# An eight-core state-space layer: head, loop and tail reworked, and all convolutions on VectorE

**Profile.** One profiled execution on the slowest core, in us unless ns is written; L12 is line 12 of the kernel. 1 busy time (PEld: TensorE's weight loads), 2 busy tenths in 40 slices (PEclk: granted clock), 3 DMA queues, 4 the chain that ended last, 5 costly groups with the idle time before them and its releaser, 6 DMA issues.

```text
span 131.5 us, 2609 instructions; the slowest of 8 cores (125.9 to 131.5 us)
## 1 busy us (share of the span) xinstructions
PE 113.4 (86%) x655; PEld 82.8 (63%) x655; DVE 96.1 (73%) x171; ACT 92.1 (70%) x179; POOL 86.3 (66%) x109
## 2 busy tenths in 40 slices
PE   4985779999974499299997999999999999979991
PEld 1323334443540355179886888998889888969980
DVE  0255868625999990929499999999889888985542
ACT  0040395199998069994999999999999998944000
POOL 2043357993696835999998999898888989400000
PEclk9999997799986869955999999999999999999999
DMA  1987300000000000000000000000000000000004
GB/s 40 253 206 174 103 0 2 0 2 5 2 0 0 0 0 0 0 0 0 5 0 2 2 0 5 0 0 0 5 2 0 2 5 0 0 0 5 0 0 160
DMA packets 3805, 3.23 MB, mean 25 GB/s; under 512 B 960, under 2 KB 3648, under 8 KB 3792
## 3 DMA queue, kind: packets, MB, share of 16 engines
q1 hardware_dynamic: 2912, 2.52, 7.3%
q10 hardware_dynamic: 880, 0.55, 1.9%
HBM read 2.55 MB, written 0.52 MB: 23 GB/s over the span
## 4 chain that ended last, share of the span: by engine, by line
PE 43%; ACT 18%; issue 12%; DVE 10%; DMA 8%; POOL 4%; ACTq 1%; SPq 1%; DVEq 0%; POOLq 0%
PE banks L950 16%; DMA x_tok<-x 8%; PE banks L936 6%; ACT hc_tok L525 5%; PE banks L851 4%; PE banks L904 4%; ACT main_decays L516 4%; PE banks L1020 3%; ACT exps L508 3%; PE banks L917 3%; PE banks L878 3%; DVE b_parts L790 2%; DVE hist L725 2%; POOL exps L410 2%; PE banks L885 2%
## 5 line engine op out<-in xcount | busy, mean ns | idle before, releaser
L410 POOL TENSOR_TENSOR exps<-exps,u 128x1024 f32<-128x1024 f32 (+1 forms) x17 | 38.5, 2265 | 6.4 <-ACT exps L508 5.9
L725 DVE TENSOR_TENSOR_SCAN hist<-main_decays,h,banks 128x512 f32<-128x512 f32 (+1 forms) x32 | 38.1, 1230 | 0.0
L950 PE MATMUL banks<-ident_sb,hc_tok 128*128 128x128 f32 x240 | 32.2, 290 | 1.9 <-ACT hc_tok L525 1.9
L950 PEld LDWEIGHTS banks<-ident_sb,hc_tok 128*128 128x128 f32 x240 | 29.6, 201 | 5.6 <-issue 5.5
L698 DVE SCALAR_TENSOR_TENSOR exps<-exps,prefix_counts_sb,banks 128x512 f32<-128x512 f32 x32 | 22.6, 744 | 11.6 <-PE banks L885 11.5
L525 ACT ACTIVATE hc_tok<-banks,bc_tok 128x256 f32<-128x256 f32 x60 | 24.0, 514 | 4.7 <-PE banks L936 4.7
L516 ACT ACTIVATE main_decays<-steps,a_col 128x512 f32<-128x512 f32 x32 | 24.1, 767 | 0.0
L508 ACT ACTIVATE exps<-steps,a_col 128x512 f32<-128x512 f32 x32 | 24.0, 755 | 0.0
L421 POOL TENSOR_SCALAR ub_tok<-u_tok,bc_tok 128x256 f32<-128x256 f32 x45 | 20.9, 484 | 2.9 <-ACT u_tok L573 2.9
L904 PE MATMUL banks<-ident_sb,ub_tok 128*128 128x128 f32 x120 | 16.6, 283 | 3.6 <-POOL ub_tok L421 2.6
L904 PEld LDWEIGHTS banks<-ident_sb,ub_tok 128*128 128x128 f32 x120 | 14.3, 147 | 4.5 <-issue 4.5
(11 more groups left out here) (118 smaller groups left out, 137.0 us busy)
## 6 DMA issues: line engine op xcount, KB each, us to landing
x_tok<-x SPq DMA_DIRECT2D x1, 512.0 KB, 10.5
x_tok<-x SPq DMA_DIRECT2D x1, 256.0 KB, 4.7
x_tok<-x ACTq DMA_DIRECT2D x1, 256.0 KB, 5.5
kern_sb<-kern ACTq DMA_DIRECT2D x1, 256.0 KB, 10.3
WdT<-wd_t SPq DMA_DIRECT2D x1, 256.0 KB, 10.6
bias_sb<-bias SPq DMA_DIRECT2D x1, 256.0 KB, 8.8
WgT<-wg_t SPq DMA_DIRECT2D x1, 256.0 KB, 8.8
WoT<-wo_t SPq DMA_DIRECT2D x1, 256.0 KB, 8.6
```

Of the source, the lines that this page charges most:

```text
L410: nc.gpsimd.tensor_tensor(eu, eu, u[:, PREFIX, halves], ALU.mult).then_inc(eu_ready, halves.stop - halves.start)
L725: nc.vector.tensor_tensor_scan(hist_slot(n)[:, h, tok], decays_slot(n)[:, h, tok], ub_ps(i)[:, tok], start, ALU.mult, ALU.add).then_inc(sc ...
L950: ins = nc.tensor.matmul(y_ps(j)[:, h, t * P:(t + 1) * P], hc_tok[:, n % 2, 2 * j + t, h * P:(h + 1) * P], ident[:], start=(n == 0 and h = ...
```

**Starting point.**

| | before |
|---|---|
| median of 3 runs (132.6 to 134.6) | 132.74 us |
| profiled execution, slowest core (span) | 131.5 us |
| profiled execution, the other seven cores | 125.9 to 130.7 us |
| TensorE busy | 113.4 us, 86% |
| VectorE busy | 96.1 us, 73% |
| ScalarE busy | 92.1 us, 70% |
| GpSimd busy | 86.3 us, 66% |
| chain of waits, by engine | PE 43%, ACT 18%, issue 12%, DVE 10%, DMA 8% |
| granted TensorE clock by stretch | 1.00 to 20 us, 0.72 in 38 to 50, 0.50 in 56 to 62, 1.00 from 62 on |

**Computes.**

```python
xn = layernorm(x)                                    # width D = 256
xc = silu(conv1d_depthwise(xn, conv_w, 4 taps) + conv_b)
delta = softplus(xc @ Wd.T + bd)
Bm, Cm = xc @ Wb.T, xc @ Wc.T                        # STATE = 16 columns each
A = -exp(log_a)                                      # D x 16
h_t = exp(A * delta_t) * h_{t-1} + delta_t * xc_t * Bm_t     # for each of the 16 states
y_t = sum over states of h_t * Cm_t
attn = (y * sigmoid(xn @ Wg.T + bg)) @ Wo.T + bo
ffn = xn @ int4(kernel) + bias + (xn @ a) @ b
out = x + attn + ffn
```

**Modification.**

- Every input is laid out on the host as it lies in the chip's memory. x is loaded in four parts over two queues.
- Normalisation is shared by GpSimd (two of four tiles) and ScalarE (the other two).
- VectorE makes all four convolutions, each from its copy in SBUF as one product and three multiply-adds. TensorE makes none, and the diagonal matrices are gone.
- Silu and Softplus are one ScalarE instruction each, with a tiny instruction of the same function ahead of each kind.
- B of the prefix is projected like B and C of the main half, token by token, and spread over partitions by four transposes for each state; its split in three bf16 parts is gone.
- One exponential of 1,024 columns takes the place of one for PREFIX and one for MAIN.
- The sums of y are matmuls with `is_transpose=True`.
- The order of TensorE's work in the loop is new, the clip of the quantised kernel moves from VectorE to GpSimd, the gate's Tanh ahead of the loop, and the last product with C from VectorE to ScalarE.

The diff, cut to its core:

```diff
-            sp.dma_start(x_tok[:, MAIN], x_tiles[MAIN]).then_inc(x_loaded[MAIN], 16)
+            sp.dma_start(x_tok[:, PREFIX, first], x_in[PREFIX][:, first]).then_inc(x_loaded[PREFIX][0], 16)
+            sp.dma_start(x_tok[:, MAIN, first], x_in[MAIN][:, first]).then_inc(x_loaded[MAIN][0], 16)
...
-            for k in range(TAPS):
-                ins = nc.gpsimd.tensor_tensor(taps[:, k], ident[:], col(TAP + k, 0).broadcast_to([P, P]), ALU.mult)
...
-                nc.scalar.activation(sp_log[:, c, h], delta_ps(c, h), ACT.Abs, bias=col(BD, h)).then_inc(sp_abs, 1)
-                nc.scalar.activation(sp_log[:, c, h], sp_log[:, c, h], ACT.Exp, scale=-1.0).then_inc(sp_exp, 1)
-                nc.scalar.activation(sp_log[:, c, h], sp_log[:, c, h], ACT.Ln, bias=1.0).then_inc(sp_ln, 1)
+                nc.scalar.activation(xc[:, c, h], acc[:, at], ACT.Silu, bias=col(CONV_B, h)).then_inc(xc_ready, 1)
+                nc.scalar.activation(to, delta_ps(c, h), ACT.Softplus, bias=col(BD, h)).then_inc(delta_ready, 1)
...
-                nc.scalar.activation(exp_slot(n)[:, h], steps[:, h, PREFIX], ACT.Exp,
-                nc.scalar.activation(decays_slot(n)[:, h], steps[:, h, MAIN], ACT.Exp,
+                nc.scalar.activation(slot(n)[:, h], steps[:, h], ACT.Exp,
+                                     scale=a_col[:, h, n:n + 1]).then_inc(exps_ready, 1)
...
+            nc.scalar.activation(tables[:, 0:1], steps[:, 0, PREFIX, 0:1], ACT.Silu)
+            normalise(PREFIX)
+            copy_turned(PREFIX, 1, 2)
+            normalise(MAIN)
+            copy_turned(MAIN, 1, 3)
+            silu(PREFIX, 1)
+            copy_turned(MAIN, 0, 4)
...
+            silu(PREFIX, 0)
+            silu(MAIN, 1)
+            silu(MAIN, 0)
+            nc.scalar.activation(tables[:, 1:2], steps[:, 0, PREFIX, 0:1], ACT.Softplus)
+            for c in (PREFIX, MAIN):
+                for h in range(HALVES):
+                    softplus(c, h)
+            nc.scalar.activation(tables[:, 2:3], steps[:, 0, PREFIX, 0:1], ACT.Exp)
...
+            def convolve(at, c, h):
+                sums = acc[:, at]
+                link(nc.vector.tensor_scalar(sums, conv_tokens(c, h, PAD), col(TAP + PAD, h), None, ALU.mult))
+                for k in range(PAD):
+                    ins = nc.vector.scalar_tensor_tensor(out=sums, in0=conv_tokens(c, h, k), scalar=col(TAP + k, h),
+                                                         in1=sums, op0=ALU.mult, op1=ALU.add)
...
+            convolve(0, PREFIX, 1)
+            convolve(1, PREFIX, 0)
...
+            convolve(2, MAIN, 1)
+            dve.wait_ge(copied_act, 3)
+            convolve(3, MAIN, 0)
+            sum_steps(0)
...
-                nc.tensor.matmul(b_ps, pick[:, n:n + 1].broadcast_to([PARTS * BROWS, P]), b_parts[:],
-                                 start=True, stop=True).then_inc(b_filled, 1)
+            def spread(to, tok, n):
+                for tt in range(TT):
+                    ins = nc.tensor.transpose(to[:, tt * P:(tt + 1) * P],
+                                              tok[:, tt, n:n + 1].broadcast_to([P, P]), ident[:])
...
                         ins = nc.tensor.matmul(y_ps(j)[:, h, t * P:(t + 1) * P],
                                                hc_tok[:, n % 2, 2 * j + t, h * P:(h + 1) * P], ident[:],
+                                               is_transpose=True,
                                                start=(n == 0 and h == 0 and t == 0),
...
+                if n > 0:
+                    if n < LAST:
+                        turn_ub(n + 1, 0)
+                        fill_b(n + 1)
...
+                    for j in range(PAIRS):
+                        sum_states(n - 1, j)
...
+                if n < LAST:
+                    pe.wait_ge(scanned, HALVES * n + 1)
+                    turn_states(n, 0, range(TT))
+                    turn_ub(n + 1, 1)
+                    pe.wait_ge(scanned, HALVES * n + 2)
+                    turn_states(n, 1, range(TT))
```

More of the change, by code:

```diff
@@ L445, in _ @@
+            pool.wait_ge(bc_ready, 1)
+            pool.wait_ge(u_tok_ready, PAIRS)
+            times_b(1)
+            for h in range(HALVES):
+                times_u(1, h)
+            for n in range(2, STATE):
+                times_b(n)
+                times_u_halves(n)
+                if n in (3, 4, 5, 6, 7, 8, 9):
+                    quantise(7 + n)
+            pool.wait_ge(bias_loaded, 16)
             nc.gpsimd.tensor_tensor(bias[:, 0], bias[:, 0], bias[:, 1], ALU.add).then_inc(bias_summed, 1)
@@ new lines, in copy_turned, with silu, softplus @@
+            def copy_turned(c, h, done):
+                act.wait_ge(transposed, done)
+                nc.scalar.copy(own_tokens(c, h), xT_ps(c, h)).then_inc(copied_act, 1)
+            def silu(c, h):
+                at = HALVES * c + (1 - h)
+                act.wait_ge(conv_done_dve, at + 1)
+                nc.scalar.activation(xc[:, c, h], acc[:, at], ACT.Silu, bias=col(CONV_B, h)).then_inc(xc_ready, 1)
+            def softplus(c, h):
+                act.wait_ge(delta_done, HALVES * c + h + 1)
+                to = delta_p[:, h] if c == PREFIX else steps[:, h, MAIN]
+                nc.scalar.activation(to, delta_ps(c, h), ACT.Softplus, bias=col(BD, h)).then_inc(delta_ready, 1)
@@ L519, in times_c, with exponentials @@
+            def exponentials(n, h):
+                act.wait_ge(steps_ready, h + 1)
+                act.wait_ge(delta_ready, HALVES + h + 1)
+                if n >= SLOTS:
+                    act.wait_ge(scanned, HALVES * (n - SLOTS) + h + 1)
+                nc.scalar.activation(slot(n)[:, h], steps[:, h], ACT.Exp,
+                                     scale=a_col[:, h, n:n + 1]).then_inc(exps_ready, 1)
             def times_c(n, j):
@@ L579, in _ @@
+            for c in (PREFIX, MAIN):
+                for h in range(HALVES):
+                    softplus(c, h)
+            nc.scalar.activation(tables[:, 2:3], steps[:, 0, PREFIX, 0:1], ACT.Exp)
+            act.wait_ge(a_ready, 1)
+            for n in range(2):
+                for h in range(HALVES):
+                    exponentials(n, h)
+            act.wait_ge(bg_halved, 1)
             for h in range(HALVES):
                 act.wait_ge(gate_done, h + 1)
-                nc.scalar.activation(gate_t[:, h], gate_ps(h), ACT.Identity, scale=0.5,
-                                     bias=col(BG, h)).then_inc(gate_copied, 1)
+                nc.scalar.activation(gate_t[:, h], gate_ps(h), ACT.Tanh, scale=0.5,
+                                     bias=col(BG, h)).then_inc(gate_ready, 1)
@@ L583, in _ @@
             for h in range(HALVES):
-                prefix_exps(3, h)
+                exponentials(2, h)
             for n in range(STATE):
@@ L702, in times_b_first, with sum_steps @@
-            def times_b_first(h):
-                dve.wait_ge(u_ready[MAIN], h + 1)
-                dve.wait_ge(b_first_done, 1)
-                dve.wait_ge(prefix_delta_ready, HALVES)
-                nc.vector.tensor_tensor(ub_ps(h), u[:, MAIN, h], b_first_ps, ALU.mult).then_inc(ub_first, 1)
+            def sum_steps(h):
+                dve.wait_ge(delta_ready, h + 1)
+                nc.vector.tensor_tensor_scan(steps[:, h, PREFIX, 1:T], delta_p[:, h, 0:T - 1],
+                                             delta_p[:, h, 0:T - 1], 0.0, ALU.add, ALU.bypass
+                                             ).then_inc(steps_ready, 1)
@@ new lines, in main_u, with first_times_u @@
+            def main_u(h):
+                dve.wait_ge(delta_ready, HALVES + h + 1)
+                nc.vector.tensor_tensor(u[:, MAIN, h], steps[:, h, MAIN], xc[:, MAIN, h],
+                                        ALU.mult).then_inc(u_ready[MAIN], 1)
+            def first_times_u(h):
+                dve.wait_ge(u_ready[PREFIX], h + 1)
+                dve.wait_ge(exps_ready, h + 1)
+                eu = slot(0)[:, h, PREFIX]
+                nc.vector.tensor_tensor(eu, eu, u[:, PREFIX, h], ALU.mult).then_inc(eu_first, 1)
@@ L795, in _ @@
-            start_state(0)
+            for j in range(PAIRS):
+                dve.wait_ge(u_turned, 1)
+                nc.vector.tensor_copy(u_tok[:, 2 * j:2 * j + 2].rearrange("p t d -> p (t d)"), banks[:, 4 + j]
+                                      ).then_inc(u_tok_ready, 1)
+            for h in range(HALVES):
+                first_times_u(h)
+                start_state(0, h)
+            for h in range(HALVES):
+                first_times_b(h)
             scan(0)
             for n in range(1, STATE):
-                start_state(n)
+                for h in range(HALVES):
+                    start_state(n, h)
@@ L912, in project_gate, with linear @@
                 ins.then_inc(gate_done, 1)
[L914 to L915 removed]
+            def linear(tt):
                 for h in range(HALVES):
[L917 to L925 removed]
@@ L927, in turn_states @@
-            def turn_states(n, j):
-                if n == 0:
```

(68 more changed lines are left out.)

726 lines of the change are left out of this document (254 added, 472 removed).

**Estimate beforehand.** The prediction took TensorE as nearly full in the last ten states, with VectorE next at 3.9 us a state; 132.7 - 2.7 (ten states) - 6 (first five) - 4.5 (head) - 1 (tail) = 118.5, said as 118 us, range 112 to 125.

**Outcome.** The edit saved 6.1% of the run time.

| | before | changed |
|---|---|---|
| median | 133.59 us (132.6 to 134.6, 4 runs) | 125.32 us (125.27 to 125.47, 4 runs) |
| profiled execution, slowest core (span) | 131.5 us | 123.6 us |
| the other seven cores | 125.9 to 130.7 us | 122.5 to 123.6 us |

The ratio is 0.939, with a 95% interval of 0.931 to 0.947: 6.1% faster. Medians here include executions in which one die ran slower at a lower granted clock; every ratio leaves them out, and where a kernel had many, its ratio is what counts.

The account below looks back on a forecast made before the run.

Parts of the forecast that it names:

- TensorE's sums would cost about 16 us less, 1 us a state: State loop, TensorE: sums of y, 32.2 us, would cost about 16 us as transposes, 1 us less for each state.
- VectorE comes next ... with handovers I take 3.9: Last ten states: behind TensorE, VectorE limits at 3.8 us a state, taken as 3.9 with handovers.
- the ten states: The last stretch, ten states at 4.17 us each up to 115.39 us: saves 10 x 0.27 = 2.7 us.
- The first five states save 6 us: States 0 to 5: short chain and earlier exponentials take the pace from 5.7 to about 4.5 us, saving 6 us.
- the exponentials' lead: First five states: exponentials made earlier, named with the short chain as the reason for the 6 us saved.
- The head gains 4.5 us: Up to state 0: serial convolutions end about 26 us; softplus steps, relu and B's split go, less table loads: 4.5 us off.
- The tail gives 1 us: Behind the last state: half the last sums of y go, saving 1 us.
- The strongest way to the other side: TensorE idles during convolutions, clock stays 1.2 GHz into the loop, head gains 5 us: about 134 us; slower: 0.03.

**Why the prediction was partly right and wrong in its size.**

The prediction was 118 us, with a range of 112 to 125. The direction was right and the time, 125.3, lay just above the range.

**The main cause of the gain.** By stretches of the slowest cores' executions, 5.3 us of the 7.9 came in the first five states and 2.9 in the head; over all cores it is 4.7 and 1.7 of 6.4. The shorter way through the first states is mainly the order of work. In the old kernel ScalarE waited 4.6 us for the turned u and made its exponentials only behind that copy, and TensorE made the gate's projection (4.5 us) between the inputs of states 0 and 1. With these two orders alone changed in the old kernel, its first three states took 14.7 us instead of 18.2 on average over the cores; the changed kernel took 13.7. State 3 shortened from 5.5 to 4.4 us, and there the clip of the quantised kernel is gone from VectorE. It had stood there 1.86 us on average, waiting for GpSimd, and 3.63 with both orders changed; wherever it took over 1 us, the state took 3.6 us more than the clip, and on the two cores where it took about 0.5 us the state took 4.3. No run took the clip alone out of the old kernel, and no run shows what the two orders are worth in the kernel's whole time (131.25 us at the quickest against 130.93 before); the account rests on the stretches. What gave the 2.9 us in the head is open as well. One candidate is the last step of B's split, which stood on VectorE for 2.83 us shortly ahead of state 0 and is gone:

```profile
41.40 2.83 DVE L790 TENSOR_TENSOR b_parts<-b_rest,b_parts 16x512 bf16<-16x512 f32 x1
```

The sums of y as transposes gave 3.6 us in all (128.94 us without them against 125.32), in the last five states and the tail. GpSimd took a part back: with its quantisation steps out of the loop the kernel took 120.3 us.

**TensorE's sums would cost about 16 us less, 1 us a state: right in kind.** They cost 13 us less by the profile's page (32.2 to 19.2), and the same edit undone in the changed kernel cost 12.5, so 0.8 us a state.

**"VectorE comes next ... with handovers I take 3.9": this step failed.** The prediction had TensorE nearly full in the ten states from 5 on, and VectorE next at 3.9 us a state. The engine behind TensorE was GpSimd. I read VectorE's 3.8 us a state and stopped there. GpSimd needs 2.36 us for the product and 1.38 for three input tiles, 3.74 a state, and the diff puts seven quantisation steps of 0.6 to 1.95 us behind states 3 to 9, the clip among them, where the old loop had four. So states 5 to 10 took 23.7 us and not 19.5, 3.2 us more than before. GpSimd's busy share was the lowest of the four on the profile's page (66%), and that hid it: in the full loop it was busy for 15.02 of 16 us. With the loop's steps left out, these states took 18.5 to 19.1 us and the kernel became 5.0 us faster. Over the ten states, which were forecast to save 2.7 us, the slowest core lost 1.0. Nor was VectorE next in the last five states: with GpSimd's steps gone they took 20.8 us, 4.2 each, with ScalarE busy without a gap. ScalarE had held the same states of the old kernel already, at 4.29 us each, so there TensorE, although nearly full, was not the limit to begin with. With the steps gone the ten states took 39.6 us on average over the cores. That this is close to ten times 3.9 is luck: it is a mean of states at 3.7 to 3.9 us and states at 4.3 behind ScalarE.

**The first five states save 6 us: right in size on the slowest core, by luck in part.** They saved 5.3 us there and 4.7 on average. Of the reason only a part was named: the exponentials' lead was, the clip's stand on VectorE and the low clock were not. The old 28.3 us held a stretch at the low clock (0.50 from 56 to 62 us) that two other cores of the same execution didn't have; these did the five states in 25.4 us, so against them the changed kernel won only 2.4. They then took 21.5 us for states 5 to 10, so that they were through the first ten states in 46.9 us, and the changed kernel needs 46.7: what it wins in the first five it gives back to GpSimd in the next five.

**The head gains 4.5 us: the term was 1.6 too large.** The convolutions were sized well (12.2 us from the first product to the last sum, forecast 11.5; they ended at 27.8 us, forecast 26, as they began at 15.6 and not at 14). What failed is what stands behind them: state 0 waited for u of the prefix on GpSimd (2.3 us), in a queue behind nine quantisation steps, which began only at 28.7 us. They wait for the scales, the scales for a maximum that VectorE now takes behind two convolutions, at 21.5 us instead of 16.6. And the convolutions themselves slowed that chain from 4.0 to 6.5 us: with their sums in PSUM in place of SBUF it took 4.0 again, and the kernel perhaps 1 us less (ratio 0.929 against 0.939, with intervals that overlap). With no quantisation on GpSimd at all, state 0 started 2.6 us earlier on average, at 38.2 to 40.2 us.

**The tail gives 1 us:** it gave 0.6 on the slowest core. Plain sums in the changed kernel made its tail 2.0 us longer (17.5 us instead of 15.5), so without the cheap sums the new tail would be 1.4 us longer than the old one. Which edit lengthens it isn't shown.

**The strongest way to the other side** was a low clock from idling during the convolutions. The clock did fall: the profile's row of the clock has 0.7 to 0.5 from 12 to 28 us, and 0.5 again at 46 to 50. It didn't hold the loop: on another core of the same execution the clock was 1.00 from 42 us on, and both took 23.0 us for the first five states. It did hold where GpSimd's work was gone. Without any quantisation, on five cores the clock fell to 0.50 and state 2 took 6.1 us, and they ended at 117.4 to 118.4 us; of the three cores that kept 1.00 from 50 to 55 us, two took 3.6 us for it and ended at 114.1 and 114.6, and the third took 4.0 and ended at 116.8.

The sum missed by 6.4 us between the profiled executions (14.2 forecast, 7.8 by stretches): 3.7 in the ten states, 1.6 in the head, 0.7 in the first five states, 0.4 in the tail.

**What to carry to other kernels.**

When a change relieves the fullest engine, work out the time of a round of the loop for every other engine, in the new assignment, before naming the next limit; a low busy share on the profile's page says nothing about an engine that is full in the loop only. Put small one-off work (here 0.5 to 2 us steps) where a gap is shown, and not in each round of the loop. And look for single instructions far above their usual time: here a step that took 0.49 us in one execution took 3.83 in another, and undid about half of what a better order had won.

**What the runs showed of the hardware.**

**VectorE and GpSimd block each other in SBUF, both ways.** A float32 clip of 128x512 on VectorE from SBUF to SBUF took 0.44 to 4.16 us. In six kernels that had it, on eight cores each, it ended 0.28 to 0.31 us behind the end of an instruction of GpSimd, every time. GpSimd's one-column instructions took 0.67 to 0.76 us while VectorE had multiply-adds whose inputs and output lay in SBUF, and 0.19 to 0.27 while the sums, one input and the output, lay in PSUM. The Trainium skill's page "SBUF — State Buffer", section "SBUF: two separate sides", says that the two share a pair of ports as an exclusive lock held for a whole instruction, taken by VectorE for its instructions in a two-port mode or, against a GpSimd instruction that reads SBUF, with two inputs in SBUF. The traces agree with that; beyond it they show VectorE waiting through as many as four boundaries of GpSimd's instructions in some executions and getting in at the first in others. What decides between the two isn't shown.

**GpSimd's time depends on the kind of arithmetic.** With tiles of 128x512, a tensor_scalar of multiply and add took 0.61 to 0.70 us in the loop of the changed kernel and one of maximum and minimum 1.95 us.

**TensorE keeps the full clock on transposes alone.** From 90 to 100 us core 1 of the changed kernel ran nothing but float32 transposes and sums issued as transposes on TensorE:

```profile
core 1: us, PE busy (x) PEld busy (x) DVE busy (x) ACT busy (x) POOL busy (x), PEclk, DMA share, GB/s
90.00:100.00 10.00, 8.14 (x67) 6.97 (x65) 9.96 (x16) 10.00 (x21) 10.00 (x10) 1.00 0.01 2
```

The granted clock was 1.00, 2.4 GHz. The Trainium skill's page "TensorE: Matmul & The Clock Gate", section "Part 4: PE-mode transpose", states that the full clock doesn't engage for transposes; here the measurement differs, and decides.

**The low clock comes at another time on each core.** In one execution of the kernel before, states 0 to 5 took 25.4 us on two cores, whose clock was 1.00 from 50 us on, and 28.3 to 28.7 on six, which had 0.50 to 0.83 for some us between 52 and 62. The slowest core then sets the time. On three cores the fall came in or just behind a pause of TensorE (2.60 us on the slowest core of the kernel before, 3.04 with both orders changed, 2.53 without any quantisation), but not every pause brought one: on another core of the run with both orders, TensorE idled 2.55 us and the clock stayed at 1.00.
